# Graph attention with its masking pass divided otherwise among three engines

**Trace summary.** One profiled execution on the slowest core, in us unless ns is written; L12 is line 12 of the kernel. 1 busy time (PEld: TensorE's weight loads), 2 busy tenths in 40 slices (PEclk: granted clock), 3 DMA queues, 4 the chain that ended last, 5 costly groups with the idle time before them and its releaser, 6 DMA issues. The chain is left out here.

```text
span 3758.4 us, 39933 instructions
## 1 busy us (share of the span) xinstructions
PE 3242.3 (86%) x14945; PEld 1373.5 (37%) x15000; DVE 2755.3 (73%) x3658; ACT 2194.2 (58%) x2135; POOL 242.7 (6%) x184
## 2 busy tenths in 40 slices
PE   7788888796599999896699999859999998899978
PEld 3212121153244444442344444424444443322226
DVE  4799999875999999837999999644233334388864
ACT  2788888634788888615798988313111111377743
POOL 1011111021000000000000000020000000011100
PEclk9999999996799999996899999979999999999989
DMA  6100000021012111113011111030111112200011
GB/s 151 36 34 22 33 22 29 33 76 37 14 26 33 34 30 29 28 37 123 23 34 34 43 42 34 28 140 1 48 42 42 42 42 70 69 24 23 22 62 45
DMA packets 118867, 163.17 MB, mean 43 GB/s; under 512 B 38520, under 2 KB 72184, under 8 KB 113592
## 3 DMA queue, kind: packets, MB, share of 16 engines
q1 hardware_dynamic: 81104, 136.29, 10.6%
q0 software_dynamic: 37632, 25.17, 4.6%
HBM read 157.05 MB, written 29.56 MB: 50 GB/s over the span
## 5 line engine op out<-in xcount | busy, mean ns | idle before, releaser
L204 PE MATMUL banks<-arena 128*128 128x512 f32 (+6 forms) x4560 | 1641.9, 515 | 138.6 <-ACT arena L1205 57.4
L204 PEld LDWEIGHTS banks<-arena 128*128 128x128 f32 (+4 forms) x4560 | 750.0, 181 | 969.2 <-issue 794.3
L1190 ACT ACTIVATE arena<-arena 128x2048 uint8<-128x2048 f32 x472 | 940.0, 1999 | 85.6 <-DVE arena L1093 72.1
L463 DVE SCALAR_TENSOR_TENSOR arena<-arena 128x2048 f32<-128x2048 f32 x384 | 890.1, 2346 | 78.0 <-PE banks L555 48.4
L555 PE MATMUL banks<-arena 128*32 128x512 f32 x7168 | 832.1, 599 | 111.9 <-DVE arena L463 111.7
L349 ACT ACTIVATE arena<-arena 128x2048 f32<-128x2048 f32 x384 | 769.7, 2006 | 189.7 <-DVE arena L463 175.7
L1075 DVE SCALAR_TENSOR_TENSOR arena<-arena 128x2048 bf16<-128x2048 f32 x276 | 648.6, 2350 | 1.3
L555 PEld LDWEIGHTS banks<-arena 128*32 128x32 f32 x7168 | 196.0, 109 | 707.0 <-DVE arena L463 381.2
L967 PE MATMUL banks<-arena 128*128 128x512 bf16 (+1 forms) x1249 | 416.0, 485 | 2.8 <-issue 1.1
L967 PEld LDWEIGHTS banks<-arena 128*128 128x128 bf16 (+1 forms) x1280 | 173.8, 139 | 202.5 <-issue 123.9
L953 PE MATMUL banks<-arena 64*128 64x512 f32 x256 | 152.8, 749 | 81.3 <-ACT arena L1184 75.8
(11 more groups left out here) (165 smaller groups left out, 2065.4 us busy)
## 6 DMA issues: line engine op xcount, KB each, us to landing
arena<-adjT POOLq DMA_DIRECT2D x48, 512.0 KB, 14.1
arena<-c SPq DMA_DIRECT2D x24, 1024.0 KB, 4.7
arena<-adjT SPq DMA_DIRECT2D x16, 1024.0 KB, 6.2
arena<-adj SPq DMA_DIRECT2D x16, 1024.0 KB, 5.1
arena<-x SPq DMA_DIRECT2D x12, 1024.0 KB, 13.3
x<-arena SPq DMA_DIRECT2D x32, 256.0 KB, 2.0
y<-arena SPq DMA_DIRECT2D x32, 256.0 KB, 2.4
arena<-L_U SPq DMA_DIRECT2D x4, 1024.0 KB, 12.0
```

The costliest lines, as they stand in the source:

```text
L204: last = nc.tensor.matmul(out, lhsT, rhs, start=(n == 0), stop=(n == len(pairs) - 1))
L463: nc.vector.scalar_tensor_tensor(Pt[:, v], Wt[:, v], 1.0, m.adj[:, jt], ALU.add, ALU.mult) \
L1190: nc.scalar.activation(out[i % 2][:, :], Es[u][:, :], func, bias=tables[u][:, MINUS, h:h + 1], accum_out=total[u]).then_inc(acc_ready, 1)
```

**Old kernel.**

| what | value |
|---|---|
| time, median of 3 runs | 3758.82 us (3757.81 to 3759.55) |
| the profiled execution | 3760.29 us, its span 3758.4 us |
| busy share of the span | PE 86%, DVE 73%, ACT 58%, POOL 6% |
| stretch 160 to 737 us (heads 1 to 15), busy of 577 us | PE 478.2, DVE 562.5, ACT 489.8, POOL 64.7 |
| granted clock in that stretch | 1.00 |
| first reciprocal of `finish` (L450), head 0 and head 14 | starts 170.25 us and 709.65 us |

**Computes.**

```python
seq = (x @ W_seq).reshape(N, H, DH)                 # N = 2048, H = 16, DH = 32
scores = score1[:, :, None] + score2[:, None, :]
scores = leaky_relu(scores, negative_slope=0.2)
scores = scores + (1.0 - adj)[None] * MASK_VAL
attn = softmax(scores, axis=-1)
hidden = einsum('hij,jhd->ihd', attn, seq)
```

**Modification.** In the first layer, from head 1 on, tiles 0, 1 and 2 of each four (twelve of sixteen a head) are computed by ScalarE and VectorE in halves of 1024 columns: ScalarE writes each half to two PSUM banks (banks 4 and 5, or 6 and 7), and VectorE reads it there and writes `Pt`. Tile 3 of each four is computed by GpSimd alone, in two passes from SBUF to SBUF, into a `Wt` buffer that TensorE then reads. GpSimd also gathers the factors g of a head into `Gs`, which it and ScalarE read. The sums of the adjacency's columns, which use bank 7, are made two a tile in the first half of head 0 and read before its end.

```diff
--- before.py
+++ after.py
@@ -236,6 +236,17 @@
     Pt = core.take(2 * N).rearrange("p (u n) -> p u n", u=2)
     ns = core.take(nb * BANK, m.w).rearrange("p (b n) -> p b n", b=nb)
     sums = lambda par, b: core.bank(nb * par + b)
+
+
+
+    shared = nb == 2
+    GROUPS, OF_DVE = 4, 3
+    HALF = N // 2
+    passed = lambda half: core.bank(4 + 2 * half, 2)
+    cols_of = lambda half: slice(half * HALF, half * HALF + HALF)
+    tile_of = lambda n: n // OF_DVE * 4 + n % OF_DVE
+    MADE = GROUPS * OF_DVE
+    Gs = core.take(2 * T, m.w + nb * BANK).rearrange("p (u t) -> p u t", u=2)
     spans = [slice(c * TC, (c + 1) * TC) for c in range(QUARTERS)]
 
     x_in = [sem(f"x_loaded{c}") for c in range(QUARTERS)]
@@ -250,7 +261,8 @@
     c_in = [sem(f"c_loaded{u}") for u in range(2)]
     relu_done, prob_done, mm_done, fin_done = sem("relu_done"), sem("prob_done"), sem("head_products"), sem("head_done")
     v_ready, ns_ready, turned = sem("values_ready"), sem("sums_moved"), sem("sums_turned")
-    fin_s, deg_done, first_done = sem("fin_chain"), sem("degree_done"), sem("front_done")
+    fin_s, deg_done, deg_moved, pool_done, pool_own, g_ready, begun = (sem(n) for n in (
+        "fin_chain", "degree_done", "degree_moved", "pool_products", "pool_chain", "factors", "pool_tiles"))
 
     def heads_in_pairs(eng, head):
 
@@ -276,7 +288,11 @@
                 sp.dma_start(cb[:, u, :], c_dram[u, :].partition_broadcast(P)).then_inc(c_in[u], 16)
             with sp.Fori(1, H // 2) as p:
                 for u in range(2):
-                    sp.wait_ge(relu_done, p * (2 * T) + (u * T + T))
+                    if shared:
+                        sp.wait_ge(relu_done, p * (4 * MADE) + (u * 2 * MADE - 4 * MADE + 3 * T))
+                        sp.wait_ge(pool_done, p * (2 * GROUPS) + (u * GROUPS - GROUPS))
+                    else:
+                        sp.wait_ge(relu_done, p * (2 * T) + (u * T + T))
                     sp.dma_start(cb[:, u, :], c_dram[bass.ds(p * 2 + u, 1), :].rearrange("a n -> (a n)")
                                  .partition_broadcast(P)).then_inc(c_in[u], 16)
             sp.wait_ge(c_in[0], 16 * (H // 2))
@@ -296,12 +312,42 @@
 
             pool.wait_ge(v_moved, T)
             pool.wait_ge(exp_ready, 2)
+            def gather_factors(h, u):
+                nc.gpsimd.tensor_copy(Gs[:, u], G[:, :, bass.ds(h, 1)].rearrange("p t o -> p (t o)")).then_inc(g_ready, 1)
+
             gather(0, 0)
             gather(1, 1)
-            with pool.Fori(1, H // 2) as p:
-                for u in range(2):
-                    pool.wait_ge(mm_done, p * (2 * T) + (u * T - T + 2))
-                    gather(p * 2 + u, u)
+            if not shared:
+                with pool.Fori(1, H // 2) as p:
+                    for u in range(2):
+                        pool.wait_ge(mm_done, p * (2 * T) + (u * T - T + 2))
+                        gather(p * 2 + u, u)
+                return
+
+            gather_factors(1, 1)
+            pool.sem_inc(pool_done, GROUPS)
+            pool.wait_ge(mm_done, T + 2)
+
+            def head(h, par, next_head):
+                pool.wait_ge(c_in[par], (h - par) * 8 + 16)
+                pool.wait_ge(g_ready, h)
+                for k in range(GROUPS):
+                    jt = 4 * k + OF_DVE
+                    pool.wait_ge(mm_done, h * T + (jt - 8 + 1 + 2))
+                    pool.sem_inc(begun, 1)
+                    nc.gpsimd.tensor_scalar(Wt[:, k % 2], cb[:, par], Gs[:, par, jt:jt + 1], 1.0, ALU.mult, ALU.max) \
+                        .then_inc(pool_own, 1)
+                    pool.wait_ge(pool_own, h * GROUPS + (k + 1 - GROUPS))
+                    nc.gpsimd.tensor_tensor(Wt[:, k % 2], Wt[:, k % 2], m.adj[:, jt], ALU.mult).then_inc(pool_done, 1)
+                    if k == 0 and next_head:
+                        pool.wait_ge(mm_done, h * T + 2)
+                        gather(h + 1, 1 - par)
+                        gather_factors(h + 1, 1 - par)
+
+            with pool.Fori(0, H // 2 - 1) as p:
+                head(p * 2 + 1, 1, True)
+                head(p * 2 + 2, 0, True)
+            head(H - 1, 1, False)
 
         @block.scalar
         def _(act):
@@ -348,12 +394,28 @@
                     g = G[:, jt, bass.ds(h, 1)]
                     nc.scalar.activation(Wt[:, v], cb[:, par], ACT.Relu, bias=-1.0, scale=g).then_inc(relu_done, 1)
 
+                def relu_half(n, half):
+                    act.wait_ge(prob_done, h * (2 * MADE) + (2 * n + half - 1 + 2 + T - 2 * MADE))
+                    nc.scalar.activation(passed(half), cb[:, par, cols_of(half)], ACT.Relu, bias=-1.0,
+                                         scale=Gs[:, par, tile_of(n):tile_of(n) + 1]) \
+                        .then_inc(relu_done, 1)
+
+                if shared and before:
+                    act.wait_ge(g_ready, h)
+                    for n in range(MADE):
+                        relu_half(n, 0)
+                        relu_half(n, 1)
+                        if n == 2:
+                            move_sums(h - 1, 1 - par)
+                    return
                 for jt in range(4):
                     relu(jt, jt % 2)
                 if before:
                     move_sums(h - 1, 1 - par)
                 for jt in range(4, T):
                     relu(jt, jt % 2)
+                if shared:
+                    act.wait_ge(deg_moved, 1)
 
             def move_sums(h, par):
                 act.wait_ge(mm_done, h * T + (T + 2))
@@ -463,21 +525,41 @@
                     nc.vector.scalar_tensor_tensor(Pt[:, v], Wt[:, v], 1.0, m.adj[:, jt], ALU.add, ALU.mult) \
                         .then_inc(prob_done, 1)
 
+                def prob_half(n, half):
+                    jt = tile_of(n)
+                    dve.wait_ge(relu_done, h * (2 * MADE) + (2 * n + half + 1 + 3 * T - 2 * MADE))
+                    if half == 0:
+                        ahead = tile_of(n - 2) if n >= 2 else tile_of(n - 2 + MADE) - T
+                        dve.wait_ge(mm_done, h * T + (ahead + 1 + 2))
+                    nc.vector.scalar_tensor_tensor(Pt[:, n % 2, cols_of(half)], passed(half), 1.0, m.adj[:, jt, cols_of(half)],
+                                                   ALU.add, ALU.mult).then_inc(prob_done, 1)
+
+                if shared and before:
+                    for n in range(MADE):
+                        prob_half(n, 0)
+                        prob_half(n, 1)
+                        if n == 5:
+                            finish(h - 1, 1 - par)
+                    return
                 for jt in range(6):
                     prob(jt, jt % 2)
                 if before:
                     finish(h - 1, 1 - par)
                 for jt in range(6, T):
                     prob(jt, jt % 2)
+                    if degree and jt == T - 3:
+                        degrees()
+                if shared:
+                    dve.wait_ge(mm_done, T + 2)
+
+            def degrees():
+                dve.wait_ge(deg_done, T)
+                nc.vector.tensor_scalar(m.rdeg[:, :], core.bank(7)[:, 0:T], 1.0, 1e-12, ALU.add, ALU.max).then_inc(deg_moved, 1)
+                dve.wait_ge(deg_moved, 1)
+                nc.vector.reciprocal(m.rdeg[:, :], m.rdeg[:, :]).then_inc(deg_moved, 1)
 
             heads_in_pairs(dve, head)
             finish(H - 1, 1)
-            if degree:
-                dve.wait_ge(deg_done, T)
-
-                link = Chain(dve, fin_s, H)
-                link(nc.vector.tensor_scalar(m.rdeg[:, :], core.bank(7)[:, 0:T], 1.0, 1e-12, ALU.add, ALU.max))
-                link(nc.vector.reciprocal(m.rdeg[:, :], m.rdeg[:, :]))
 
         @block.tensor
         def _(pe):
@@ -548,12 +630,20 @@
 
             def head(h, par, before):
                 def products(jt, v):
-                    pe.wait_ge(prob_done, h * T + (jt + 3))
-
+                    tile_ = Pt[:, v]
+                    if not (shared and before):
+                        pe.wait_ge(prob_done, h * T + (jt + 3))
+                    elif jt % 4 < OF_DVE:
+                        n = jt // 4 * OF_DVE + jt % 4
+                        tile_ = Pt[:, n % 2]
+                        pe.wait_ge(prob_done, h * (2 * MADE) + (2 * n + 2 + 2 + T - 2 * MADE))
+                    else:
+                        tile_ = Wt[:, jt // 4 % 2]
+                        pe.wait_ge(pool_done, h * GROUPS + (jt // 4 + 1))
                     for b in range(nb):
                         for i in range(IB):
                             last = nc.tensor.matmul(sums(par, b)[i * Q:(i + 1) * Q, :], Vs[:, par, jt, b * Q:(b + 1) * Q],
-                                                    Pt[:, v, i * BANK:(i + 1) * BANK], start=False, stop=False,
+                                                    tile_[:, i * BANK:(i + 1) * BANK], start=False, stop=False,
                                                     skip_group_check=True)
                     last.then_inc(mm_done, 1)
 
@@ -568,8 +658,9 @@
```

(5 more changed lines are left out.)

**Outcome.** New time over old: 1.0353, so slower.

The kernel became slower: 3891.89 us in the median (3891.53 to 3892.34, four runs) against 3759.19 us, a ratio of 1.0353, 95% interval 1.0335 to 1.0371. The forecast was 3,690 us.

The account below looks back on a forecast made before the run. VectorE was taken to bound heads 1 to 15; ring 30.4, previous head's end 0.9 and other work 2.7 us make about 34 us a head. Fifteen heads save 68 us, head 0 loses about 1: 3,690 us, between 3,652 and 3,722.

Parts of the forecast that it names:

- The step that failed: GpSimd, each head: eight passes of 2048 columns take at most 31 us alone, with 1.7 us for gathers, just under the new head.
- The ports: VectorE beside GpSimd: with one VectorE input in PSUM, passes do not collide and neither engine's passes are lengthened.
- The ring of two halves: ScalarE and VectorE alternating on two PSUM halves: 2.53 us a tile with hand-overs, 30.4 us for twelve tiles.
- The head without a GpSimd limit: Heads 1 to 15, GpSimd keeping up: about 34 us a head instead of 38.5 us.
- One term behind that sum: End of head 0: the change loses about 1 us there.
- A head in its turn gained: Heads 1 to 15: each takes 4.5 us less, fifteen giving 68 us.
- The stated way to a slower kernel: GpSimd's long passes collide: 61 us a head for eight, GpSimd sets the pace, at least 4,000 us; chance of slower 0.10.

**Why the prediction was wrong.**

**The main cause.** The change gave GpSimd two passes for every fourth tile, and the first, which multiplies by a factor and takes the maximum with 1, takes 7.16 us for 2048 columns. With the second pass, 4.09 us, and the gathers that makes 47.0 us of unbroken work a head, against 38.5 us for a whole head before. GpSimd, not VectorE, sets the pace; every head waits for it, and 15 heads lose 127 of the 133 us. With this first pass left out, the kernel took 3693.24 us, 64 us less than before.

**The step that failed.** The prediction said that eight GpSimd passes of 2048 columns are at most 31 us alone, just under the new head. It took the length of all eight from a two-input multiply in the trace before, 1.92 us for 1024 columns, on the unspoken assumption that a one-input pass cannot be slower. Four two-input passes did cost what that row says and a little more, 4.09 us against 3.84 us. Four one-input passes cost 7.16 us. The term was 31 us and measured 45 us (4 × 11.3 us), and a margin of under 2 us (31 and 1.7 us for the gathers, against a head of 34 us) could not stand that. No row of the trace before had GpSimd running such an operation; it should have been treated as unpriced.

**What it consists of.** In one kernel with four forms side by side, a copy of the tile took 1.89 us, the multiply by a factor alone 5.45 us, multiply and maximum with two constants 7.09 us, and the form of the change 7.16 us. So the second operation adds 1.7 us, and with two operations it hardly matters whether the factor is a constant. The first multiply already takes 3.6 us more than a copy; how much of that is arithmetic and how much the factor read per partition was not separated. The Trainium skill (GPSIMD Engine Reference, "Engine selection" under "When to use GPSIMD") calls one-input elementwise work on GpSimd roughly line-rate. The copy, at 0.92 ns a column, fits that here; the multiply and maximum, at 3.5 ns a column, does not, and the measurement decides.

**The ports: right.** The prediction said that VectorE and GpSimd would not collide once VectorE read one input from PSUM. All of VectorE's half passes took 1.21 to 1.23 us, and GpSimd's gathers fell from 2.12 and 2.69 us to 1.08 and 0.63 us. The sixty long passes took 7.15 to 7.17 us whether VectorE worked or not. With the halves put back into SBUF, and nothing else altered, VectorE's half pass grew to 2.50 us in the mean and the kernel to 4155.28 us (one run). The Trainium skill (SBUF — State Buffer, "Who interferes with whom") states both halves of this: a VectorE instruction with at most one SBUF input, outside the 2-port perf modes, does not contend with GpSimd, and one with two contends with a GpSimd instruction that reads SBUF. These runs agree.

**The other terms: near, partly by luck.** The ring of two halves, in which ScalarE may refill a half of PSUM only when VectorE has read it, was put at 2.53 us a tile. With no tile on GpSimd it turned in 2.50 us, made of 1.22 us on VectorE, 1.12 us on ScalarE and about 0.16 us for the two hand-overs together. The head without a GpSimd limit was put at 34 us and the kernel at 3,690 us; with the long pass left out they were 33.6 us and 3,693 us. One term behind that sum was off: head 0 was to lose about 1 us, and VectorE began head 1 at 160.38 instead of 155.4 us, 5 us later. In head 0 TensorE now made two of the adjacency's column sums a tile, and its tile took 2.74 instead of 2.34 us; then VectorE waited 2.38 us for TensorE before its first half. A head in its turn gained 4.9 instead of 4.5 us, 6 us over fifteen, and hid that loss; that the whole time came out within 3 us is in part luck.

The stated way to a slower kernel was GpSimd setting the pace through a collision, at 4,000 us or more. GpSimd did set the pace, but its own length did it, without any collision.

**What the halves cost.** With all sixteen tiles of a head on ScalarE and VectorE, by halves through PSUM, the kernel took 3807.80 us, 1.3% above before, since 2.50 us a tile is longer than VectorE's full pass before, about 2.27 us from start to start where nothing disturbs it. That figure, and what the gathers cost VectorE before, are in these lines of the kernel before (start us, duration us):

```profile
371.19 30.76 DVE L463 SCALAR_TENSOR_TENSOR arena<-arena 128x2048 f32<-128x2048 f32 x13
402.88 11.38 DVE L463 SCALAR_TENSOR_TENSOR arena<-arena 128x2048 f32<-128x2048 f32 x5
...
389.42 3.20 POOL L292 TENSOR_TENSOR arena<-arena 128x512 f32 x1 [35.05 <-PE banks L555]
392.57 2.69 POOL L294 COPY arena<-arena 128x512 f32 x1
```

A pass takes 2.29 us, so the five without a gather beside them start (11.38 − 2.29) / 4 = 2.27 us apart, and the thirteen with one (30.76 − 2.29) / 12 = 2.37 us apart: the gather costs VectorE about 12 × 0.10 = 1.2 us. Handing halves over in PSUM thus saves this collision and still makes a head 2.9 us longer. It pays only if GpSimd then takes enough tiles in less time than the head lasts.

**What to carry to other kernels.**

When work moves to an engine that runs with a thin margin, price each instruction from a row of the same operation on the same engine; a length taken from another operation is no bound, even from one with more inputs. On GpSimd here a two-input multiply (4.09 us) was cheaper than a one-input multiply and maximum (7.16 us). Add up the engine's whole work in one period before believing that it keeps up, and weigh the case where its plain length is too great beside the case where it collides.

**What the runs showed of the hardware.**

- GpSimd, 128 x 2048 in SBUF, float32 out: copy 1.89 us, multiply by a second input in bf16 4.09 us, multiply by a factor 5.45 us, multiply and maximum 7.09 us with constants and 7.16 us with the factor.
- When VectorE with two SBUF inputs met GpSimd's long passes, VectorE paid most: 2.50 instead of 1.22 us for a half in the mean, the longest 5.54 us, against 8.25 instead of 7.16 us and 4.76 instead of 4.09 us on GpSimd. In the kernel before, beside GpSimd's short passes, GpSimd paid more: 2.69 instead of 0.62 us for a copy of 512 columns and 2.12 instead of 1.08 us for the multiply, 3.1 us together, against some 1.2 us on VectorE.
- TensorE's granted clock in the stretch 300 to 650 us fell from 1.00 to 0.93 while it waited for GpSimd (255 us busy of 350 instead of 290), and was 1.00 again with the long pass left out. It was not what set the pace, since GpSimd's own work without a gap already fills the head.
